# Spilling and gathering q and k by part and by operand, with the engine orders of both stages drawn up anew

## What was changed

Each of the three parts of q and k is spilled by a transfer of its own as soon as it is there (six transfers for three; the first two parts of q are written twice by one transfer). The gathers are split into steps by operand, `f_qs` and `f_ks` for `f_stack`, and each waits only for the spill of its own operand and its own pad. In the first pass the third part of k is made on VectorE, not on GpSimd. All nine orders are new: in the first pass both pads of batch 0 stand first on ScalarE, zeros stand first on GpSimd, the pads of batch 1 stand behind the splits of pass 1, and VectorE normalises x of batch 1 ahead of the first remainders.

```diff
-SPILLED = {"q": 16 * 2, "k": 16}
+SPILLED = 16 * PARTS
...
 STAGE1_SP = """
-    f_spill:0.0-1 f_stack:0.0-2 f_spill:1.0-1 f_stack:1.0 minus:0 f_stack:1.1-2 a_spill:0.0-1 a_stack:0.0-2
...
+    f_spill:0.0-5 f_qs:0.0 f_ks:0.0 f_qs:0.1 f_ks:0.1 f_qs:0.2 f_ks:0.2 f_spill:1.0-5 minus:0 f_qs:1.0 f_ks:1.0
...
 STAGE1_POOL = """
-    constants:0 scale:0 scale:1 zeros:0 split_q:0 split_k:0 pad:1.0-1 split_q:1 values:0.0-1 split_k:1 values:0.2-7
...
+    zeros:0 scale:0 scale:1 split_q:0 split_q:1 pad:1.0 values:0.0 pad:1.1 split_k:1 values:0.1 constants:0
...
 STAGE1_ACT = """
-    pad:0.0 xT:0 f_q:0 f_k:0 f_v:0 pad:0.1 woT:0 xT:1 w4_size:0 f_v:1 f_k:1 f_q:1 wf:0 f_exps:0.0-63 f_exps:1.0-6
...
+    pad:0.0-1 xT:0 f_q:0 f_k:0 xT:1 w4_size:0 f_k:1 f_v:0 f_v:1 f_q:1 woT:0 wf:0 f_exps:0.0-63 f_exps:1.0-7 f_u:0
...
 STAGE1_DVE = """
-    f_stats:0.0 f_apply:0 f_stats:1.0 w4_quantise:0.0-2 f_q:0 f_k:0 f_apply:1 w4_quantise:0.3-7 f_k:1 f_q:1
-    w4_copy:0.0 f_max:0.0-11 f_invert:0.0 f_max:0.12-14 a_weights:0 f_max:0.15-19 f_invert:0.1 f_max:0.20-25
...
+    f_stats:0.0 f_apply:0 f_stats:1.0 w4_quantise:0.0-2 f_apply:1 f_q:0 w4_quantise:0.3 f_k:0 w4_quantise:0.4
+    split_k:0 w4_quantise:0.5-7 f_k:1 f_q:1 w4_copy:0.0 f_max:0.0-9 f_invert:0.0 f_max:0.10-16 a_weights:0
...
+        def split(eng, p, w):
+
+            eng.wait_ge(part2[w], p + 1)
+            if p >= 1:
+                eng.wait_ge(spilled[w], SPILLED * p)
+            eng.tensor_tensor(parts[w][:, 2, :], rest[w][:, :], parts[w][:, 1, :],
+                               ALU.subtract).then_inc(part3[w], 1)
...
-            def spill(n, p, w):
-
-                b = n % NB
-                sp.wait_ge(part3[w], p + 1)
+            def spill(n, p, i):
+
+                b, w, part = n % NB, "qk"[i // PARTS], i % PARTS
+                sp.wait_ge((part1, part2, part3)[part][w], p + 1)
+                src = parts[w][:, part, :]
                 if w == "k":
-                    sp.dma_start(scr_k[b].rearrange("j p t -> p j t"), parts["k"][:, :, :]).then_inc(spilled["k"], 16)
-                    return
-                sp.dma_start(scr_q[b, 0:PARTS].rearrange("j p t -> p j t"), parts["q"][:, :, :]).then_inc(spilled["q"], 16)
-                sp.dma_start(scr_q[b, PARTS:2 * PARTS - 1].rearrange("j p t -> p j t"),
-                             parts["q"][:, 0:PARTS - 1, :]).then_inc(spilled["q"], 16)
-
-            def stack(layer, n, p, c):
+                    sp.dma_start(scr_k[b, part], src).then_inc(spilled["k"], 16)
+                elif part == PARTS - 1:
+                    sp.dma_start(scr_q[b, part], src).then_inc(spilled["q"], 16)
+                else:
+                    sp.dma_start(scr_q[b, part:part + PARTS + 1:PARTS].rearrange("j p t -> p j t"),
+                                 src.unsqueeze(1).broadcast_to([P, 2, SEQ])).then_inc(spilled["q"], 16)
+
+            def stack(layer, n, p, w, c):
 
                 b = n % NB
                 if c == 0:
-                    for w in "qk":
-                        sp.wait_ge(spilled[w], SPILLED[w] * (p + 1))
+                    sp.wait_ge(spilled[w], SPILLED * (p + 1))
                     if layer == "f" and n < NB:
-                        sp.wait_ge(padded[b], 2)
+                        sp.wait_ge(padded[b], "qk".index(w) + 1)
...
-                    for operand, src in ((ks[b], scr_k[b]), (qs[b], scr_q[b, v:v + PARTS])):
-                        sp.dma_start(operand[rows, first:end, :].rearrange("p h t -> p (h t)"),
-                                     src.rearrange("j (d h) t -> (j d) (h t)", d=DH)[:, first * SEQ:end * SEQ]
-                                     ).then_inc(stacked[b][c], 16)
+                    operand, src = (qs[b], scr_q[b, v:v + PARTS]) if w == "q" else (ks[b], scr_k[b])
+                    sp.dma_start(operand[rows, first:end, :].rearrange("p h t -> p (h t)"),
+                                 src.rearrange("j (d h) t -> (j d) (h t)", d=DH)[:, first * SEQ:end * SEQ]
+                                 ).then_inc(stacked[b][c], 16)
...
+                if step == "split_k":
+                    split(dve, n, "k")
```

More of the change, by code:

```diff
@@ L80 @@
 STAGE1_SP = """
-    f_spill:0.0-1 f_stack:0.0-2 f_spill:1.0-1 f_stack:1.0 minus:0 f_stack:1.1-2 a_spill:0.0-1 a_stack:0.0-2
-    rows:0.0-2 a_spill:1.0-1 rows:0.3 a_stack:1.0-2 rows:1.0-2 f_spill:2.0-1 rows:1.3 f_stack:2.0-2 f_spill:3.0-1
-    f_stack:3.0-2
+    f_spill:0.0-5 f_qs:0.0 f_ks:0.0 f_qs:0.1 f_ks:0.1 f_qs:0.2 f_ks:0.2 f_spill:1.0-5 minus:0 f_qs:1.0 f_ks:1.0
+    f_qs:1.1-2 f_ks:1.1-2 a_spill:0.0-5 a_qs:0.0 a_ks:0.0 a_qs:0.1 a_ks:0.1 a_qs:0.2 a_ks:0.2 rows:0.0-1
+    a_spill:1.0-1 rows:0.2 a_spill:1.2-5 a_qs:1.0 a_ks:1.0 rows:0.3 a_qs:1.1 a_ks:1.1 a_qs:1.2 a_ks:1.2 rows:1.0-2
@@ L84 @@
+    f_spill:2.0-5 rows:1.3 f_qs:2.0 f_ks:2.0 f_qs:2.1-2 f_ks:2.1-2 f_spill:3.0-5 f_qs:3.0 f_ks:3.0 f_qs:3.1 f_ks:3.1
+    f_qs:3.2 f_ks:3.2
 """
 STAGE1_POOL = """
-    constants:0 scale:0 scale:1 zeros:0 split_q:0 split_k:0 pad:1.0-1 split_q:1 values:0.0-1 split_k:1 values:0.2-7
-    values:1.0 norm:0 values:1.1 scale:2 values:1.2-3 split_q:2 split_k:2 values:1.4-7 max:0.0-1 norm:1 causal:0.0-1
-    scale:3 max:0.2 causal:0.2-3 split_q:3 causal:0.4 split_k:3 max:0.3 causal:0.5-11 max:1.0-1 causal:1.0-1 scale:4
@@ L89 @@
-    max:1.2 causal:1.2 split_q:4 split_k:4 causal:1.3 max:1.3 causal:1.4-11 values:2.0-1 scale:5 values:2.2-3
-    split_q:5 values:2.4 split_k:5 values:2.5-7 values:3.0-6 norm:2 values:3.7 q_scale:0 divide_x:0 norm:3 scale_x:0
+    zeros:0 scale:0 scale:1 split_q:0 split_q:1 pad:1.0 values:0.0 pad:1.1 split_k:1 values:0.1 constants:0
+    values:0.2-7 values:1.0 norm:0 values:1.1-2 scale:2 values:1.3 split_q:2 split_k:2 values:1.4-7 max:0.0-1 norm:1
+    causal:0.0-2 scale:3 causal:0.3 max:0.2 causal:0.4-5 split_q:3 split_k:3 max:0.3 causal:0.6-11 max:1.0-1
@@ L91 @@
+    causal:1.0 scale:4 max:1.2 causal:1.1-3 split_q:4 split_k:4 max:1.3 causal:1.4-11 values:2.0-3 scale:5
+    values:2.4 split_q:5 split_k:5 values:2.5-7 values:3.0-6 norm:2 values:3.7 q_scale:0 divide_x:0 norm:3 scale_x:0
 """
 STAGE1_ACT = """
-    pad:0.0 xT:0 f_q:0 f_k:0 f_v:0 pad:0.1 woT:0 xT:1 w4_size:0 f_v:1 f_k:1 f_q:1 wf:0 f_exps:0.0-63 f_exps:1.0-6
-    f_u:0 f_exps:1.7-17 gelu:0.0 f_exps:1.18-25 xT:2 f_exps:1.26-30 a_q:0 f_exps:1.31-35 a_k:0 f_exps:1.36-63 mT:0.0
-    f_u:1 a_exps:0.0-4 mT:0.1 a_exps:0.5-7 gelu:1.0 a_exps:0.8-17 xT:3 a_q:1 mT:0.2 a_k:1 a_u:0.0 a_exps:0.18-22
@@ new lines @@
+    f_exps:1.8-22 gelu:0.0 f_exps:1.23-31 xT:2 f_exps:1.32-34 a_q:0 f_exps:1.35 a_k:0 f_exps:1.36-63 mT:0.0 f_u:1
+    a_exps:0.0-4 mT:0.1 a_exps:0.5-9 gelu:1.0 a_exps:0.10-16 xT:3 a_exps:0.17-18 a_q:1 mT:0.2 a_exps:0.19 a_u:0.0
+    a_k:1 a_u:0.1 a_exps:0.20-28 mT:0.3 a_exps:0.29 a_u:0.2 a_exps:0.30-39 a_u:0.3 mT:1.0 cT:0 mT:1.1 a_exps:1.0-12
+    xT:4 f_q:2 mT:1.2 f_k:2 a_u:1.0 a_exps:1.13-22 mT:1.3 a_exps:1.23-24 f_v:2 a_exps:1.25 a_u:1.1 a_exps:1.26-38
+    a_u:1.2 a_exps:1.39 f_exps:2.0-7 a_u:1.3 f_exps:2.8-18 cT:1 f_exps:2.19-39 xT:5 f_exps:2.40-42 f_q:3
@@ L101 @@
+    f_exps:2.43-45 f_k:3 f_v:3 f_exps:2.46-63 f_exps:3.0-8 f_u:2 f_exps:3.9-63 gelu:2.0 f_u:3 size_x:0 gelu:3.0
+    q_xT:0
 """
 STAGE1_DVE = """
-    f_stats:0.0 f_apply:0 f_stats:1.0 w4_quantise:0.0-2 f_q:0 f_k:0 f_apply:1 w4_quantise:0.3-7 f_k:1 f_q:1
-    w4_copy:0.0 f_max:0.0-11 f_invert:0.0 f_max:0.12-14 a_weights:0 f_max:0.15-19 f_invert:0.1 f_max:0.20-25
-    f_invert:0.2 f_max:0.26-37 f_invert:0.3 f_max:0.38-44 f_invert:0.4 f_max:0.45-50 f_invert:0.5 f_max:0.51-59
-    f_invert:0.6 f_max:0.60-63 f_max:1.0-2 f_invert:0.7 f_max:1.3-11 f_invert:1.0 wo:0 f_max:1.12-16 ff:0
@@ L107 @@
[L107 to L116, removed]
@@ L117 @@
-    f_max:3.35-45 f_invert:3.4 f_max:3.46-49 ff:2 f_max:3.50-51 f_invert:3.5 f_max:3.52-59 f_invert:3.6
-    f_max:3.60-63 f_invert:3.7 f_x:2.0 q_stats:0 wo:3 q_apply:0 scales_x:0 ff:3 round_x:0 f_x:3.0
+    f_stats:0.0 f_apply:0 f_stats:1.0 w4_quantise:0.0-2 f_apply:1 f_q:0 w4_quantise:0.3 f_k:0 w4_quantise:0.4
+    split_k:0 w4_quantise:0.5-7 f_k:1 f_q:1 w4_copy:0.0 f_max:0.0-9 f_invert:0.0 f_max:0.10-16 a_weights:0
+    f_max:0.17-18 f_invert:0.1 f_max:0.19-27 f_invert:0.2 f_max:0.28-35 f_invert:0.3 f_max:0.36-42 f_invert:0.4
@@ new lines @@
+    f_max:0.43-52 f_invert:0.5 f_max:0.53-57 f_invert:0.6 f_max:0.58-63 f_max:1.0-3 f_invert:0.7 f_max:1.4-12
+    f_invert:1.0 wo:0 f_max:1.13-21 ff:0 f_max:1.22-23 f_invert:1.1 f_max:1.24-27 f_x:0.0 a_stats:0.0 f_invert:1.2
+    f_max:1.28-29 a_apply:0 f_max:1.30-34 f_invert:1.3 f_max:1.35-38 a_q:0 f_max:1.39 a_k:0 f_max:1.40-42
+    f_invert:1.4 f_max:1.43-50 f_invert:1.5 f_max:1.51-56 a_max:0.0-1 f_max:1.57-58 f_invert:1.6 f_max:1.59-61
+    a_max:0.2-3 f_max:1.62-63 a_max:0.4-7 f_invert:1.7 a_max:0.8-22 wo:1 ff:1 a_v:0 a_max:0.23-28 f_x:1.0
@@ new lines @@
+    a_stats:1.0 a_max:0.29-30 a_apply:1 a_max:0.31-34 a_q:1 a_max:0.35-38 a_k:1 a_max:0.39-43 a_u:0.0-1 a_v:1
```

(87 more changed lines are left out.)

52 lines of the change are left out of this document (28 added, 24 removed).

## The computation

```python
def _L0_ffn_ref(x, Wq, Wk, Wv, Wo, Wff):
    ...
    q = split_heads(x @ Wq)
    k = split_heads(x @ Wk)
    v = split_heads(x @ Wv)
    scores = jnp.einsum('bqd,bkd->bkq', q, k) / jnp.sqrt(jnp.asarray(D, x.dtype))
    attn = jax.nn.softmax(scores, axis=-1)
    ...
x = x + 0.5 * _L0_ffn_ref(_layernorm(x, axis=-1), ...)
x = x + _L0_attn_ref(_layernorm(x, axis=-1), ...)
x = x + 0.5 * _L0_ffn_ref(_layernorm(x, axis=-1), ...)
x = x + 0.5 * _L1_ffn_ref(_layernorm(x, axis=-1), ...)
x = x + _L1_attn_ref(_layernorm(x, axis=-1), ...)
x = x + 0.5 * _L1_ffn_ref(_layernorm(x, axis=-1), ...)
```

## Baseline

| | before |
|---|---|
| time, median of 3 runs | 482.67 us |
| profiled execution, its own time | 482.79 us |
| its span, slowest core | 481.1 us |
| spans of the eight cores | 473.8 to 481.1 us |
| TensorE busy | 357.9 us (74%) |
| VectorE busy | 396.5 us (82%) |
| ScalarE busy | 317.5 us (66%) |
| GpSimd busy | 166.7 us (35%) |
| DMA moved | 24.19 MB |

### One profiled run, no edit

The page is one execution under the profiler, slowest core; times in us unless marked ns, Lnnn a source line. Parts: engine busy times, 40 slices in busy tenths (PEclk is TensorE's granted clock), DMA queues, the critical chain, the costliest instruction groups (busy, mean ns, idle before and its releaser), DMA issues. The chain is left out here.

```text
span 481.1 us, 6843 instructions; the slowest of 8 cores (473.8 to 481.1 us)
## 1 busy us (share of the span) xinstructions
PE 357.9 (74%) x2012; PEld 161.3 (34%) x2019; DVE 396.5 (82%) x904; ACT 317.5 (66%) x813; POOL 166.7 (35%) x251
## 2 busy tenths in 40 slices
...
GB/s 117 129 169 74 83 131 25 1 2 95 157 34 3 91 139 60 14 130 148 0 52 109 127 0 1 1 1 67 0 1 1 1 0 0 1 1 1 1 0 44
DMA packets 18175, 24.19 MB, mean 50 GB/s; under 512 B 3767, under 2 KB 15418, under 8 KB 17274
## 3 DMA queue, kind: packets, MB, share of 16 engines
...
...
## 5 line engine op out<-in xcount | busy, mean ns | idle before, releaser
L619 ACT ACTIVATE exps<-ring,f_negmax 128x512 f32<-128x512 f32 x256 | 172.8, 786 | 8.5 <-DVE f_negmax L824 8.5
L824 DVE TENSOR_REDUCE f_negmax<-ring 128x1 f32<-128x512 f32 x256 | 156.7, 676 | 8.8 <-PE ring L1022 8.0
L1022 PE MATMUL ring<-qs,ks 125*128 125x512 bf16 x256 | 83.4, 391 | 23.9 <-ACT exps L619 20.8
L619 ACT ACTIVATION_READ_ACCUMULATOR exps<-ring,f_negmax 128x1 f32 x256 | 78.2, 306 | 0.0
L1035 PE MATMUL f_av<-exps,f_vs 128*32 128x512 f32 x512 | 66.9, 620 | 4.6 <-POOL f_vs L542 4.2
L542 POOL TENSOR_TENSOR f_vs<-f_v,f_inv 128x64 f32<-128x64 f32 x32 | 9.5, 296 | 150.6 <-DVE f_inv L831 150.6
L1022 PEld LDWEIGHTS ring<-qs,ks 125*128 125x128 bf16 x256 | 21.4, 97 | 104.7 <-ACT exps L619 90.8
L912 DVE TENSOR_REDUCE a_mx<-ring 128x1 f32<-128x384 f32 (+3 forms) x88 | 49.7, 630 | 0.1
L1051 PE MATMUL ring<-ks,qs 125*128 125x128 bf16 (+3 forms) x128 | 28.0, 301 | 2.8 <-ACT exps L619 1.1
L1070 PE MATMUL ring<-qs,ks 128*128 128x128 bf16 (+3 forms) x121 | 22.0, 296 | 1.2 <-issue 0.3
L1035 PEld LDWEIGHTS f_av<-exps,f_vs 128*32 128x32 f32 x512 | 12.0, 110 | 29.1 <-issue 20.2
...
## 6 DMA issues: line engine op xcount, KB each, us to landing
...
```

Of the source, the lines that this page charges most:

```text
L619: act.activation(pt[q % NBUF][:, j, i * SEQ:(i + 1) * SEQ], bank("f_scores", n, r), ACT.Exp, bias=f_negmax[:, r % 16:r % 16 + 1], accum_ou ...
L824: dve.tensor_reduce(f_negmax[:, r % 16:r % 16 + 1], bank("f_scores", n, r), AX.X, ALU.max, negate=True).then_inc(f_max_done, 1)
L1022: pe.matmul(dst, ks[b][0:MROW, h, kb * P:(kb + 1) * P], qs[b][0:MROW, h, :], start=True, stop=True).then_inc(f_sc_pe, 1)
```

## On the chip

New time over old: 0.9549, so faster.

The kernel after takes 459.66 us (median of 4 runs, 458.98 to 461.82) beside 482.20 us for the kernel before (4 runs). The ratio is 0.9549, with a 95% interval from 0.9516 to 0.9581: 4.5% faster, 22.5 us by the medians. The profiled execution took 458.98 us, its slowest core 457.3 us.

A forecast was written before the change was run, and what follows sets the result against it. The prediction took VectorE to set the pace before the first maxima and ScalarE behind them. It summed 482.67 - 6 (earlier start) + 0.5 (pads) to about 477 us, range 470.5 to 483.5.

The forecast's parts named there:

- the other new orders I count as zero, with a wide margin: All new engine orders not worked out, including those of later layers: they change many places by little, counted as zero.
- the spills and gathers of later passes should bring little, as their data is mostly ahead of need: Passes after the first: transfers by part and operand should gain little; no size in us was given.
- the stretch before the first maxima: Start of the kernel, where VectorE sets the pace: maxima start at about 29 to 30 us, not 35.68; 6 us gained.
- the loss of 7.54 us: Normalising batch 1 on VectorE: 8.65 us against 1.11 for batch 0, held off by GpSimd's two memsets; should go.
- the sum itself: Start of the first maxima: 35.68 - 7.54 + 1 = 29.1 us, taken as 6 us gained.
- The subtraction that VectorE took over: Before the first maxima: VectorE gets one subtraction in exchange, estimated at about 1 us.
- The half microsecond that I gave back: Between the maxima: the moved pads fall on copies of weights and can hold VectorE again, about 0.5 us lost.
- the rival: First maxima: memsets hold VectorE two times 3.51 us, and later layers wait 3 us or more; about 486 us, slower 0.15.
- the passes run at a fixed rate behind the start: Score passes behind the first maxima: ScalarE, busy 39.30 of 40 us, sets the pace; an earlier start carries through fully.
- have slack: Gathers before the first maxima: six issued by about 26.1 us, 9.6 us ahead of the maxima, so they allow the earlier start.

## Looking back

### Why the prediction was wrong

The forecast was faster, 477 us within 470.5 to 483.5; measured were 459.66 us. The direction held, the size did not: 5 us were forecast and 22.5 us came.

The main cause of the outcome is the order of the steps in stage 2, and the step of the prediction that failed is "the other new orders I count as zero, with a wide margin". With the four orders of stage 2 put back to the old ones, and all else new, the kernel took 471.88 us: these orders alone are worth 12.2 of the 22.5 us. Two pieces of them were shown by themselves on the kernel before. Moving one ScalarE step, the magnitudes of x for the last layer, ahead of four gelus gave 4.1 us, because VectorE and all behind it had idled 4.38 us for a step whose input lay ready. Taking the new sequence for the first FP4 layer alone gave 6.1 us (4.1 to 8.1); what in it does so is not shown by a run. The profile before could have said where to look: in the 20 us behind the last update of x in stage 1 no engine is busy for more than 14.09 us, and the long idle times before single steps can be read from the timeline. I read the first 40 us of the kernel closely and gave the last 160 us a zero.

The second step that failed is that "the spills and gathers of later passes should bring little, as their data is mostly ahead of need". That was true of the kernel before, and of it only. The new spills and gathers put into the old orders took 481.64 us, a ratio of 0.9999: nothing. But the new orders move the steps that need gathered data forward, and with the old whole spills under them the kernel took 471.84 us, 12.2 us more than the kernel after; TensorE's matmuls then wait 13.9 us in stage 1 for gathers, 3.7 us with spills by part. So the need moved with the order, and the two halves of the change can't be priced one by one. Of the 9.8 us of stage 1 neither half brings anything without the other, although one piece of the new orders, the two memsets of GpSimd moved to a later place, is worth 5.1 us by itself.

Right in the main was the stretch before the first maxima. I said that GpSimd's two memsets hold VectorE, that the loss of 7.54 us goes, and that the maxima start at about 29.1 us; in the kernel after they start at 28.22 us. Moving only the two memsets, on the kernel before, brought the normalisations from 8.65 to 1.94 us, the start from 35.68 to 28.89 us and the time down by 5.1 us, where I had counted 6 in all for this stretch (the sum itself, 35.68 - 29.14, makes 6.5). So the memsets account for 6.71 of the 7.54 us, and the other 0.83 us lie beside a subtraction on GpSimd. The Trainium skill, on its page "SBUF — State Buffer" under "Who interferes with whom", says that a shared pair of ports is locked for a whole instruction by GpSimd or by some operations of VectorE; the trace agrees for these normalisations, 8.65 us beside the memsets and 1.11 us with GpSimd idle. The subtraction that VectorE took over, put at about 1 us, took 0.68 us.

The half microsecond that I gave back for memsets falling on the copies between the maxima was not seen: the one copy that began under a memset, of 96x128 from PSUM, took 0.28 us, as before without one. Nor did the rival come true by which the memsets hold up the maxima: with only the memsets moved, twelve maxima took 7.29 us under them and 7.25 us without. The same section of the Trainium skill says that VectorE's tensor_reduce never contends on trn2, and the trace agrees by these two numbers.

Right too was that the passes run at a fixed rate behind the start: ScalarE is busy 40.00 of 40 us, and the value sums of the first pass leave PSUM 7.5 us earlier, as the first maxima do. That the gathers "have slack" was right of the kernel before; in the kernel after the first scores wait 2.15 us for them, and VectorE, free from 26.94 us on, waits 1.28 us for the scores. So that 28.22 lies near 29.1 is in part luck: the sum went by VectorE, and the gather sets the start.

The range, 6.5 us to either side, was drawn for the terms that I had worked out. The "wide margin" for orders that I had not looked at was not in it on the faster side.
